# A block of query projections moved from the FFN's first group into the opening

### What is the reference?

```python
xn = layernorm(x)                                  # [2, 16384, 1024]
q1, q2 = heads(xn @ Wq1), heads(xn @ Wq2)          # 16 heads of 64
k1, k2, v = heads(xn @ Wk1), heads(xn @ Wk2), heads(xn @ Wv)   # 2 groups
q1, k1, q2, k2 = rope(...)
# windows of 256 keys, one every 128 tokens; the first L window-rows are kept
a = softmax(q1 k1' / 8) v - lam * softmax(q2 k2' / 8) v
s = a @ Wout + bout
h = silu(xn @ (w_gate / 127)) * (xn @ (w_up / 127))            # hidden 3072, int32 weights
x = x + s * silu(h @ (w_down / 127))
```

### What does the change do?

Block 2 is projected in the opening with the nine resident pairs, its normalised rows and rotation table in the SBUF place of the output weights, whose load waits until the block is through. The attention units, row loads and weight casts get new beats. SyncE's wait on the first normalised row stands ahead of row load 4 in place of 5. The first pair is cast in one piece per partition (4096 B written) and not in four.

```diff
 def _beats():
-    for n in range(12):
-        if 0 <= n - 3:
-            out += [("P", 1, JORD[n - 3], 0), ("P", 1, JORD[n - 3], 1)]
+    for n in range(16):
         if n < 9:
             out += [("P", 0, JORD[n], 0), ("P", 0, JORD[n], 1), ("S", 0, JORD[n], 0)]
-    out += [("V", 0, 0, 0), ("W", 0, 0, 0), ("V", 1, 0, 0)]
+        for blk, lag in ((1, 2), (2, 7)):
+            if 0 <= n - lag < 9:
+                out += [("P", blk, JORD[n - lag], 0), ("P", blk, JORD[n - lag], 1)]
+    out += [("V", 0, 0, 0), ("W", 0, 0, 0), ("V", 1, 0, 0), ("V", 2, 0, 0)]
...
-            if g < 2 and m % 2 == 0 and 4 <= m <= 20:
+            if g == 1 and m % 2 == 0 and 4 <= m <= 20:
                 j = JORD[(m - 4) // 2]
-                out += [("P", g + 2, j, 0), ("P", g + 2, j, 1)]
+                out += [("P", 3, j, 0), ("P", 3, j, 1)]
...
-LV = lambda q: 17 if q < 16 else 13
+LV = lambda q: 17 if q < 12 else 13
 def ub(u):
     if u < 64:
-        return GS[0] - 4 + 2 * u
+        return 58 + (31 * u) // 16
     if u < 128:
-        return GS[0] + 130 + (11 * (u - 64)) // 4
-    return GS[0] + 306 + (5 * (u - 128)) // 2
+        return 183 + (27 * (u - 64)) // 10
+    return 356 + (5 * (u - 128)) // 2
...
-NI = 17
-STAT_INIT = {5: 0, 6: 1, 7: 3, 8: 5, 9: 9, 10: 12, 11: 15, 12: 18, 13: 21, 14: 24, 15: 27, 16: 30}
-LOAD_INIT = {9: 0, 10: 3, 11: 5, 12: 7, 13: 9, 14: 11, 15: 15, 16: 18}
+NI = 21
+STAT_INIT = dict(zip(range(5, NI), (0, 1, 3, 5, 11, 15, 19, 23, 27, 30, 33, 36, 39, 42, 45, 48)))
+LOAD_INIT = {s: STAT_INIT[s] - 7 for s in range(9, NI)}
...
+        o_wo = at[0]
         wo_sb = sb("wo_sb", [128, 8, 8, 128], BF16)
+        xna2 = sb("xna2", [128, 8, 512], BF16, over=o_wo)
+        tab_2 = sb("tab_2", [128, 3, 512], F32, over=o_wo + 8192)
+        xna = [xna0, xna1, xna2, xna1]
...
                 for s in range(9):
-                    if s == 5:
+                    if s == 4:
                         e.wait_ge(s_no, 1)
                     load_rows(s)
...
                 def load_pair(j):
-                    e.dma_start(out=w_pair[j][:].rearrange("p (x a) b c -> p x (a b c)", x=4),
-                                in_=wqk[j].rearrange("p (x k) -> p x k", x=4),
-                                max_dma_last_dim=2048).then_inc(s_wp[j], 16)
+                    x = 1 if j == JORD[0] else 4
+                    e.dma_start(out=w_pair[j][:].rearrange("p (x a) b c -> p x (a b c)", x=x),
+                                in_=wqk[j].rearrange("p (x k) -> p x k", x=x),
+                                max_dma_last_dim=8192 // x).then_inc(s_wp[j], 16)
...
-                    if b % 5 == 3 and b < 30:
-                        load_pair(JORD[3 + b // 5])
-                    if b == 30:
+                    if b in (1, 6, 11, 16, 22, 28):
+                        load_pair(JORD[3 + (1, 6, 11, 16, 22, 28).index(b)])
+                    if b == 36:
                         e.dma_start(out=wv_sb[:].rearrange("p a b -> p (a b)"), in_=wv).then_inc(s_wv, 16)
-                    if b in (33, 36, 40, 44):
-                        cast_weights((33, 36, 40, 44).index(b))
+                    if b in (42, 46, 50, 54):
+                        cast_weights((42, 46, 50, 54).index(b))
                     if b == GS[0] + 2:
+                        e.wait_ge(s_ff, FFN_OF(POS["V", 2, 0, 0]) + 1)
+                        e.wait_ge(s_dr, FFN_OF(POS["P", 2, JLAST, 1]) + 1)
                         e.dma_start(out=wo_sb[:].rearrange("p a b c -> p a (b c)"),
...
+                    if b == 12:
+                        e.dma_start(out=tab_2[:], in_=tab[:, :, 1152:1664]).then_inc(s_t2, 16)
```

More of the change, by code:

```diff
@@ L45, in _beats @@
                 out += [("G", g, m, h), ("U", g, m, h)]
-            if g < 2 and m % 2 == 0 and 4 <= m <= 20:
+            if g == 1 and m % 2 == 0 and 4 <= m <= 20:
                 j = JORD[(m - 4) // 2]
-                out += [("P", g + 2, j, 0), ("P", g + 2, j, 1)]
-            if g < 2 and m == 5:
-                out.append(("V", g + 2, 0, 0))
+                out += [("P", 3, j, 0), ("P", 3, j, 1)]
+            if g == 1 and m == 5:
+                out.append(("V", 3, 0, 0))
         ds.append(len(out))
@@ L143, in _rows @@
 def _rows():
-    seq, at = [("A", i) for i in range(9)] + [("F", i) for i in range(8)], [None] * 17
+    seq, at = [("A", i) for i in range(13)] + [("F", i) for i in range(8)], [None] * 21
     for g in range(3):
-        if g < 2:
+        if g == 1:
             for i in range(4):
-                seq.append(("A", 9 + 4 * g + i))
+                seq.append(("A", 13 + i))
                 at.append(GS[g] - 8 + 4 * i)
@@ L198, in _weight_tiles @@
             key = ("gu", bt[1], bt[2])
-        elif bt[0] == "P" and bt[1] >= 2:
+        elif bt[0] == "P" and bt[1] >= 3:
             key = ("p", bt[1], bt[2])
@@ L348, in build_nc @@
         xt = [sb(f"xt{i}", [128, 512], F32) for i in range(3)]
-        xna = sb("xna", [128, 8, 512], BF16, over=o_z)
+        xna1 = sb("xna1", [128, 8, 512], BF16, over=o_z)
         tab_sb = sb("tab_sb", [128, 3, 512], F32, over=o_z + 8192)
@@ L405, in build_nc @@
         s_t1 = mksem("s_t1")
+        s_t2 = mksem("s_t2")
         s_rq = mksem("s_rq")
@@ L445, in load_rows, with load_table @@
                     e.dma_start(out=xrow[XS[s]][:], in_=src[128 * i:128 * i + 128, :]).then_inc(s_x[XS[s]], 16)
[L447 to L452, removed]
+                def load_table():
+                    e.wait_ge(s_ff, FFN_OF(O_B[15]) + 1)
+                    e.dma_start(out=tab_sb[:], in_=tab[:, :, TB(3):TB(3) + 512]).then_inc(s_tab, 16)
                 def store_heads(i):
@@ L516, in transpose_rows @@
                     else:
-                        g, c = (i - 9) // 4, (i - 9) % 4
-                        e.wait_ge(s_ff, FFN_OF(O_B[15] if g == 1 else POS["V", 1, 0, 0]) + 1)
-                        dst = xna[:, :, 128 * c:128 * c + 128]
+                        c = i - 13
+                        e.wait_ge(s_ff, FFN_OF(O_B[15]) + 1)
+                        dst = xna1[:, :, 128 * c:128 * c + 128]
                     e.dma_start_transpose(out=dst, in_=xr[s % 2][:]).then_inc(s_xt[s % 2], 16)
@@ L569, in _ @@
                         transpose_rows(TR_AT[b])
-                    if b - 1 in GS[0:2]:
-                        load_table(GS.index(b - 1) + 2)
+                    if b - 1 == GS[1]:
+                        load_table()
                     while wd_next < len(WD_LOADS) and b >= _wd_beat(wd_next):
@@ L697, in project @@
                     take_bank(RB[b][0])
-                    if blk_ < 2:
-                        w, src = w_pair[j], xna0 if blk_ == 0 else xna
+                    src = xna[blk_]
+                    if blk_ < 3:
+                        w = w_pair[j]
                         if o == 0:
                             e.wait_ge(s_wp[j], 16)
-                            e.wait_ge(s_ax, 5 if blk_ == 0 else 10)
+                            e.wait_ge(s_ax, (5, 10, 14)[blk_])
                     else:
                         _, x, _, n, _, _, _, _ = WT[WT_OF["p", blk_, j]]
-                        w, src = wgu[x][:].rearrange("p (k o) c -> p k o c", o=2), xna
+                        w = wgu[x][:].rearrange("p (k o) c -> p k o c", o=2)
                         if o == 0:
@@ L731, in project_v @@
                     e.wait_ge(s_wv, 16)
-                    src = xna0 if blk_ == 0 else xna
+                    src = xna[blk_]
                     cs = [4] if kind == "W" else [0, 1, 2, 3]
@@ L879, in rope @@
                     if o == 0:
[L880 to L883, removed]
+                        if j == JORD[0]:
+                            e.wait_ge((s_tab, s_t1, s_t2, s_tab)[blk_], 32 if blk_ == 3 else 16)
                         if i >= 2:
@@ L886, in rope @@
                     src = ring_bank(RB[b][0]).unsqueeze(1).to_broadcast([128, 2, 512])
-                    angles = (tab_1 if blk_ == 1 else tab_sb)[:, 1 - o:3 - o, :]
+                    angles = (tab_sb, tab_1, tab_2, tab_sb)[blk_][:, 1 - o:3 - o, :]
                     turn((r_o if o else r_e)[i % 2][:], src, angles, j).then_inc(s_dr, 1)
@@ L1025, in evict_rows @@
                     elif s < 9:
-                        dst = xna[:, :, 128 * (s - 5):128 * (s - 5) + 128]
+                        dst = xna1[:, :, 128 * (s - 5):128 * (s - 5) + 128]
+                    elif s < 13:
+                        dst = xna2[:, :, 128 * (s - 9):128 * (s - 9) + 128]
                     else:
-                        dst = xn_fm[:, :, 128 * (s - 9):128 * (s - 9) + 128]
+                        dst = xn_fm[:, :, 128 * (s - 13):128 * (s - 13) + 128]
                     e.activation(dst,
```

### Where does the old version spend its time?

The page is one execution under the profiler, slowest core; times in us unless marked ns, Lnnn a source line. Parts: engine busy times, 40 slices in busy tenths (PEclk is TensorE's granted clock), DMA queues, the critical chain, the costliest instruction groups (busy, mean ns, idle before and its releaser), DMA issues.

```text
span 1490.3 us, 26884 instructions; the slowest of 8 cores (1467.2 to 1490.3 us)
## 1 busy us (share of the span) xinstructions
PE 1388.1 (93%) x7252; PEld 618.4 (41%) x7394; DVE 941.7 (63%) x1584; ACT 776.8 (52%) x2437; POOL 796.2 (53%) x1320
## 2 busy tenths in 40 slices
PE   4885879799989999999999999999999999999998
PEld 2442333234434434444444444444444444444443
DVE  4764757568756566777766656666666566666321
ACT  4322646456645555555556655666656555665300
POOL 3663657667655555666646654444466544444411
PEclk9997989899999999999999999999999999999999
DMA  9989999999998989999998954344789553332633
GB/s 245 191 132 184 164 138 134 144 148 166 171 256 216 262 192 163 179 187 180 201 307 228 237 124 114 92 107 100 188 231 214 161 119 91 97 100 65 194 113 132
DMA packets 311383, 248.34 MB, mean 167 GB/s; under 512 B 214465, under 2 KB 271810, under 8 KB 311234
## 3 DMA queue, kind: packets, MB, share of 16 engines
q1 hardware_dynamic: 261664, 196.79, 56.2%
q0 software_dynamic: 48080, 47.98, 24.6%
q10 hardware_dynamic: 1490, 1.84, 0.4%
HBM read 213.19 MB, written 45.68 MB: 174 GB/s over the span
## 4 chain that ended last, share of the span: by engine, by line
PE 76%; DMA 9%; SPq 4%; DVE 3%; issue 3%; ACT 2%; POOL 2%; DVEq 0%; POOLq 0%; ACTq 0%
PE ps L790 37%; PE ps L807 21%; PE ps L821 7%; PE ps L712 5%; PE ps L754 4%; DMA wgu<-wgu_i 3%; PE ps L773 2%; DMA scr_q<-eo 2%; DMA w_pair<-wqk 2%; SPq L479 1%; DMA dT<-d_sb 1%; SPq L529 1%; POOL eo L622 1%; DVE negm L912 1%; DMA xrow<-x_attn 1%
## 5 line engine op out<-in xcount | busy, mean ns | idle before, releaser
L790 PE MATMUL ps<-xn_fm,wgu 128*128 128x512 bf16 x2998 | 679.1, 381 | 22.4 <-DMA wgu<-wgu_i 8.1
L1050 ACT ACTIVATE p_sb<-ps,negm 128x256 bf16<-128x256 f32 x1024 | 473.5, 474 | 400.6 <-DVE negm L912 397.8
L631 POOL TENSOR_SCALAR p_sb<-p_sb,rz 128x256 bf16<-128x256 bf16 x512 | 252.7, 494 | 479.8 <-DVE rz L917 479.2
L790 PEld LDWEIGHTS ps<-xn_fm,wgu 128*128 128x128 bf16 x3072 | 292.3, 98 | 385.9 <-issue 52.4
L912 DVE TENSOR_REDUCE negm<-ps 128x4 f32<-128x1024 f32 x256 | 312.0, 1219 | 137.5 <-PE ps L754 137.0
L807 PE MATMUL ps<-h_sb,wd_sb 128*128 128x512 bf16 x1500 | 342.0, 380 | 3.6 <-issue 2.5
L633 POOL TENSOR_SCALAR p_sb<-p_sb,rz,lamt 128x256 bf16<-128x256 bf16 x512 | 286.3, 559 | 0.0
L1038 ACT ACTIVATE th<-ps,zbias 128x512 f32<-128x512 f32 x256 | 175.9, 687 | 206.8 <-PE ps L807 105.6
L807 PEld LDWEIGHTS ps<-h_sb,wd_sb 128*128 128x128 bf16 x1536 | 147.8, 98 | 185.8 <-issue 12.9
L930 DVE SCALAR_TENSOR_TENSOR hu<-th,ps 128x512 bf16<-128x512 f32 x192 | 131.4, 684 | 136.0 <-ACT th L1038 133.6
L1050 ACT ACTIVATION_READ_ACCUMULATOR p_sb<-ps,negm 128x1 f32 x1024 | 209.2, 204 | 0.0
(11 more groups left out here) (63 smaller groups left out, 682.7 us busy)
## 6 DMA issues: line engine op xcount, KB each, us to landing
wd_sb<-scr_wd SPq DMA_DIRECT2D x46, 768.0 KB, 5.7
wgu<-wgu_i POOLq DMA_DIRECT2D x48, 512.0 KB, 9.9
wgu<-scr_gu SPq DMA_DIRECT2D x48, 512.0 KB, 3.7
xrow<-x_ffn SPq DMA_DIRECT2D x32, 512.0 KB, 6.3
xt<-x_res SPq DMA_DIRECT2D x64, 256.0 KB, 4.4
out<-xt SPq DMA_DIRECT2D x64, 256.0 KB, 3.5
scr_gu<-wgu SPq DMA_DIRECT2D x24, 512.0 KB, 7.3
scr_q<-eo SPq DMA_DIRECT2D x36, 256.0 KB, 6.2
```

The costliest lines, as they stand in the source:

```text
L631: e.tensor_scalar(p_sb[r][:, h, 0, :], p_sb[r][:, h, 0, :], rz[:, r, 2 * h:2 * h + 1], CY, ALU.mult, ALU.mult)
L790: ins = e.matmul(ring_bank(RB[b][0]), wgu[x][:, 8 * up + k, :], xn_fm[:, k, 512 * half:512 * half + 512], start=(k == 0), stop=(k == 7))
L1050: ins = e.activation(p_sb[u % 4][:, h, p, :], score_ps(u)[:, h, p, :], AF.Exp, bias=negm[:, u % 4, i:i + 1], scale=1.0, accum_out=zs[:, u ...
```

### What were the times without the change?

| | before |
|---|---|
| median of 3 runs, us | 1499.73 (1494.01 to 1504.09) |
| profiled execution, its time, us | 1491.83 |
| its span on the slowest core, us | 1490.3 |
| PE busy | 1388.1 us (93%) |
| DVE / ACT / POOL busy | 63% / 52% / 53% |
| DMA moved | 248.34 MB, mean 167 GB/s |
| HBM read / written | 213.19 / 45.68 MB |
| chain that ended last | PE 76%, DMA 9%, SPq 4%, DVE 3%, issue 3% |

### What happened to the run time?

Faster: a run takes 1.3% less time than it did.

| | before | after |
|---|---|---|
| median, us | 1498.1 (1494.01 to 1504.09, 4 runs) | 1477.65 (1473.23 to 1482.1, 4 runs) |
| ratio | 1 | 0.9865 (95% interval 0.9828 to 0.9901) |
| profiled execution, its time, us | 1491.83 | 1482.1 |
| its span on the slowest core, us | 1490.3 (core 2) | 1480.5 (core 6) |

A forecast was written before the change was run, and what follows sets the result against it. The prediction took the kernel as bound by TensorE, busy 93% of the span, so only idle time and clock could be won. It summed 14 + 4 + 8 + 1 - 6 = 21 us, 1499.7 to 1479 us, range 1460 to 1502.

The forecast's parts named there:

- The query wait: Opening: first scores wait 15.3 us for the first query chunk; 14 us counted back, plus 4 us from a higher clock.
- Total arithmetic is unchanged: 144 matmuls, 31.5 us, go from group 0 into the opening; this cancels unless idle time changes.
- Thinner traffic in group 0: Group 0 loses nine casts, row loads, table and stores; transfers about a fifth less dense, 8 of 21.5 us idle back.
- The opening's cost: Opening: added rows, table and stores, 5.3 MB, some 29 us at 180 GB/s, mostly hidden by matmuls; 6 us charged.
- 29 us as the way to a loss: Opening waits all 29 us, group 0 keeps its stalls, only the query wait returns: 1515 us; slower by over 1%, chance 0.12.
- The first pair's wider packets: Wider packets of the first pair may give 1 us where a pair holds the chain for 23.5 us.
- The opening's terms: Opening: 14 us for the query wait, 4 us of clock and 1 us for wider packets gained, 6 us of cost charged.
- the traffic term: Group 0: less dense transfers after the casts, row loads, table and stores leave, put at 8 us of idle time back.

The follow-up runs named there:

- two runs that removed one: Kernel before with the first attention unit moved later: ratio 0.9935. Changed kernel with loads of query chunks 1 and 2 issued 11 and 26 beats later: 0.9876.

### Why the prediction came out close, and which steps were off

The main cause of the gain is that block 2's work, and above all its nine casts of projection weights, no longer stands in group 0's gate and up stage, since block 2 is projected where its pairs are resident. That stage shortened by 17 us more than the matmuls moved out of it, and TensorE's idle time in it fell from 20.6 to 8.2 us (means of the cores). Two runs show from both sides that the casts are enough for a gain of this size. Dropping only these casts from the kernel before, and with them their hold on the weight buffers, with block 2 left in group 0, gave a ratio of 0.9832 (0.9737 to 0.9927), no less than the change's 0.9865 (0.9828 to 0.9901). Adding nine such casts to the changed kernel brought it back to 0.9996 (0.9965 to 1.0028) of the time before. Moving the 31.5 us of matmuls gained nothing by itself, as forecast.

By which path the casts cost time in the kernel before is not shown. Of the 12.4 us of idle time that left, 9.2 us were block 2's own waits (transposed rows 5.1, value beat 2.2, pair casts 1.9), and with the casts alone taken out its wait for rows stayed (4.4 us) while every wait for weights went. The casts also held the weight buffers: FFN casts are issued 16.5 us ahead of their use before the change, 21.8 after it and 25.7 with the casts alone taken out. Traffic, buffers and block 2's own waits were not taken apart.

The forecast of 1479 us (measured: 1477.65) was a sum whose terms were off in both directions.

- **The query wait, put at 14 us and 4 us of clock.** The wait of TensorE for its first queries did vanish (15.3 us on the slowest core, 11.2 us as a mean of the eight). But the opening's idle time fell only from 40.9 to 38.6 us. The rows keep TensorE waiting 4 us longer, and about 5 us went to rotations, the longest of which waits for a head store issued behind the query loads. Removing the query wait alone in the kernel before gave a ratio of 0.9935: the opening lost 14.2 us and the next stage gained 12.8, where VectorE then waited 21.7 us for a row. This term was mis-sized: about 2 us of idle time in the change. The clock did come back: 0.97 at 100 to 140 us where it had been 0.76 on the slowest cores. But with all its terms the opening was to return 13 us, and it grew by 33.7 us where 33.5 us of block 2's work were moved into it.
- **"Total arithmetic is unchanged", put at nothing.** Block 2's rows are now transposed by 32 matmuls in the opening where DMA did it before. TensorE's transposes of rows took 14.4 us and not 12.0.
- **Thinner traffic in group 0, put at 8 us.** The right stage, undersized: 12.4 us of idle time and some 5 us more, from a higher clock and from attention work that the new beats placed elsewhere. The reasoning about a density "a fifth" lower was loose: as means of the cores the rate in this stage went from 159 to 149 GB/s and the DMA share from 1.19 to 1.16, and transposes landed no sooner (11.9 us at the median before, 12.9 after). Which transfers stand beside each other matters: with the nine casts added, one core's transposes landed in 16.8 us at the median, not 12.9, and VectorE waited 46.5 us for them, not 11.2. The Trainium skill, on its page "DMA: Bandwidth & Descriptors", section "Issuing engines are not separate DMA queues", says that transfers issued by different engines run on the same 16 DMA engines and interleave. By that rule GpSimd's casts can slow SyncE's transposes, and the trace agrees (12.9 to 16.8 us).
- **The opening's cost, put at 6 us, with 29 us as the way to a loss.** The added rows, table and stores did not fill the queues: the DMA share fell from 0.91 to 0.78 over the opening. The price was paid in the waits named above, and is in that balance.
- **The first pair's wider packets, put at 1 us.** No gain is to be seen: the first projection began at 24.1 us as a mean of the cores, 22.3 before. This part was not tried alone.
- **Not foreseen: the down stage of group 0,** 5.8 to 7.4 us longer. About 1.6 us of it is attention work that the new beats put there, the rest idle time and a lower clock. Three quads of values (a quad is four attention units) put back to their old distance behind the scores removed the wait for transposes there, but the stage stayed (132.3 against 132.8 us). The cause of the idle time is open.

So the sum came close in part by luck. The opening's terms were 13 us too hopeful and the down stage's loss of 7 us was missing; the traffic term was 9 us too small. With the measured terms the sum is some 11 us as a mean of the cores in the profiled executions (16 in a second one of the changed kernel), where 21 was forecast and the medians of the slowest core give 20.5.

### What carries over to other kernels?

Where a stage's DMA queues are full, price each kind of transfer by what waits behind it: nine casts with results nobody used cost 18 us by the medians. A wait seen on the matrix engine can be a buffer that another engine can't reuse before a DMA lands, so follow the named engine's own waits one step further. And take a single long wait as an upper bound: two runs that removed one (15.3 and 5.5 us on the slowest cores) shortened their own stage by 14.2 and 4.6 us and lengthened the next by 12.8 and 8.2. In both, what VectorE then waited for stood behind eight query loads in SyncE's list, which took 16.5 and 20.2 us to issue: when a load gets a new beat, look at what is issued behind it.

### What did the runs show of the hardware?

The DMA share alone didn't tell here how long a given transfer takes. On core 5 from 140 to 400 us, the changed kernel and the one with nine casts more both show 1.10:

```profile
140.00:400.00 260.00, 251.15 (x1385) 105.05 (x1384) 189.38 (x314) 163.79 (x569) 173.94 (x293) 1.00 1.10 160
```

```profile
140.00:400.00 260.00, 232.44 (x1249) 96.24 (x1248) 170.94 (x281) 145.91 (x510) 164.15 (x271) 0.95 1.10 151
```

Yet the median landing of a transpose in this stretch was 10.2 us in the first and 16.8 us in the second, and of an FFN weight transfer 11.2 and 15.8 us. TensorE was 18.7 us less busy, at a granted clock of 0.95 and not 1.00. As means of the cores over group 0's gate and up stage, the nine casts and the kernel before with its first scores moved later both had a share of 1.17, and their transposes landed in 15.6 and 10.6 us at the median.
